# Attention tile reordered: output projection among the next tile's transposes, state products between them

### Which function is being tuned?

```python
def step(state, inp):
    qi, ki, vi = inp
    scores = jnp.einsum('bhid,bhjd->bhij', qi, ki) * diag_decay
    o = jnp.einsum('bhij,bhjv->bhiv', scores, vi) + jnp.einsum('bhid,bhdv->bhiv', qi * q_decay, state)
    state = block_decay * state + jnp.einsum('bhjd,bhjv->bhdv', ki * k_decay, vi)
    return (state, o)
...
qkv = x @ w_qkv.T
q, k, v = jnp.split(qkv, 3, axis=-1)
...
q = _lrpe(q, theta, offset=0)      # concat(x * cos, x * sin): head width 32 -> 64
k = _lrpe(k, theta, offset=0)
...
return y @ w_proj.T
...
x = _layernorm(x + _L0_attn_ref(x, L0_attn_w_qkv, L0_attn_w_proj, L0_attn_theta), axis=-1)
```

### What does the change do?

The order of the work in a tile changes on three engines; no operation is added or dropped, and GpSimd's order stays. On TensorE the output projection of tile t-1 now stands between transpose groups 1 and 2 of tile t, the product that updates the state stands between groups 3 and 4, and the state's part of the output stands between score groups 1 and 2. VectorE and ScalarE get orders that match: VectorE updates the state ahead of the score decays, and multiplies the state's part by its decay ahead of the rotations; ScalarE copies the normed tile's transposes after oH, and v at the head of the next tile. The last output projection follows the last tile. The bodies of the helpers `transposed`, `scores`, `evacuate` and `decay` are the loops' bodies of before, unchanged.

```diff
-            def attention(t, first, last):
-
-                for g in range(6):
...
+            def transposed(t, g):
+                which, h0 = g % 3, 8 * (g // 3)
...
+            def scores(t, g):
+                if g == 0:
...
+            def from_state(t):
                 pe.wait_ge(state_lo, t + 1)
                 pe.wait_ge(o_ready, t)
+                pe.wait_ge(evac_dve, t * 3 + 2)
...
+            def to_state(t):
                 pe.wait_ge(k_mul, t + 1)
...
-                if not last:
-                    proj(t + 1, 0, bank[0], q_ready)
-                if not first:
-                    pe.wait_ge(s_decayed, t * 4 + 4)
-                    xt_transposes(pe, t - 1, t - 1, hlA, bank[5])
-                if not last:
-                    pe.wait_ge(state_ready, t + 1)
-                    proj(t + 1, 1, bank[1], k_ready)
+
+            def from_chunk(t):
...
+
+            def out_proj(t):
+                pe.wait_ge(o_lo, t + 1)
+                o = (oH, oL)
+                three(bank[4][:, :], lambda a, k: o[a][:, k, :], lambda b, k: Wproj[:, b, k, :]).then_inc(y_ready, 1)
+
+            def attention(t, first, last):
+                transposed(t, 0)
+                transposed(t, 1)
+                if not first:
+                    out_proj(t - 1)
+                transposed(t, 2)
+                transposed(t, 3)
+                to_state(t)
+                transposed(t, 4)
+                transposed(t, 5)
+                scores(t, 0)
+                scores(t, 1)
+                from_state(t)
+                scores(t, 2)
+                scores(t, 3)
+                if not last:
+                    proj(t + 1, 0, bank[0], q_ready)
+                    pe.wait_ge(state_ready, t + 1)
+                    proj(t + 1, 1, bank[1], k_ready)
+                if not first:
+                    pe.wait_ge(s_decayed, t * 4 + 4)
+                    xt_transposes(pe, t - 1, t - 1, hlA, bank[5])
+                from_chunk(t)
                 if not last:
                     pe.wait_ge(q_mul, t + 2)
                     proj(t + 1, 2, bank[0], v_proj)
-                pe.wait_ge(o_lo, t + 1)
-                o = (oH, oL)
-                three(bank[4][:, :], lambda a, k: o[a][:, k, :], lambda b, k: Wproj[:, b, k, :]).then_inc(y_ready, 1)
 
             attention(0, True, False)
             with pe.Fori(1, NT - 1) as t:
                 attention(t, False, False)
             attention(NT - 1, False, True)
+            out_proj(NT - 1)
...
+            def evacuate(t, g):
+                dve.wait_ge(trans_ready, t * 6 + g + 1)
...
+            def decay(t, g):
+                dve.wait_ge(s_ready, t * 4 + g + 1)
...
+            def residual_a(t):
+                dve.wait_ge(y_ready, t + 1)
+                dve.scalar_tensor_tensor(resA, bank[4][:, :], 1 / WS, tile(t), ALU.mult, ALU.add).then_inc(r_ready, 1)
+
+            def norm_a(t):
+                dve.wait_ge(r_ready, t + 1)
+                ln_stats(resA, 0)
+
+            st = state.rearrange("p h d -> p (h d)")
+            ot = oT.rearrange("p a b -> p (a b)")
+
             def attention(t, first, last):
-                for g in (1, 3, 5):
-                    dve.wait_ge(trans_ready, t * 6 + g + 1)
-                    h0 = 8 * (g // 3)
-                    dst = (QA, QB, KA)[g % 3]
-                    dve.tensor_copy(dst[:, h0:h0 + 8, :].rearrange("p a b -> p (a b)"),
-                                    bank[3][:, :].bitcast(F16)).then_inc(evac_dve, 1)
+                evacuate(t, 1)
                 if not first:
-                    ln_apply(t - 1, tile(t - 1), resA, 0)
-                for g in range(4):
-                    dve.wait_ge(s_ready, t * 4 + g + 1)
-                    i = dve.tensor_tensor(Sd[:, 4 * g:4 * g + 4, :].rearrange("p a b -> p (a b)"), bank[4 + g % 2][:, :],
-                                          decT[:, 4 * g:4 * g + 4, :].rearrange("p a b -> p (a b)"), ALU.mult)
-                    i.then_inc(s_decayed, 1)
-
+                    residual_a(t - 1)
+                evacuate(t, 3)
+                if not first:
+                    norm_a(t - 1)
                 kp = keep[:, bass.ds(t, 1)]
                 own.did(dve.scalar_tensor_tensor(state, state, kp, decS.unsqueeze(2).to_broadcast([P, HEADS, HD]), ALU.mult, ALU.mult))
                 own.settle()
                 dve.wait_ge(kv_ready, t + 1)
-                st = state.rearrange("p h d -> p (h d)")
                 dve.scalar_tensor_tensor(st, bank[1][:, :], kp, st, ALU.mult, ALU.add).then_inc(state_ready, 1)
+                evacuate(t, 5)
+                decay(t, 0)
+                decay(t, 1)
+                if not first:
+                    ln_apply(t - 1, tile(t - 1), resA, 0)
+                decay(t, 2)
+                decay(t, 3)
                 dve.wait_ge(state_hi, t + 1)
                 dve.tensor_tensor(stateL, st, stateH, ALU.subtract).then_inc(state_lo, 1)
+                dve.wait_ge(inter_ready, t + 1)
+                own.did(dve.tensor_tensor(ot, bank[6][:, :], qdec.rearrange("p a b -> p (a b)"), ALU.mult))
                 if not last:
                     rotate(t + 1, 0)
                     rotate(t + 1, 1)
-                ot = oT.rearrange("p a b -> p (a b)")
-                dve.wait_ge(inter_ready, t + 1)
-                own.did(dve.tensor_tensor(ot, bank[6][:, :], qdec.rearrange("p a b -> p (a b)"), ALU.mult))
                 own.settle()
                 dve.wait_ge(pv_ready, t + 1)
                 dve.tensor_tensor(ot, ot, bank[7][:, :], ALU.add).then_inc(o_ready, 1)
                 dve.wait_ge(o_hi, t + 1)
                 dve.tensor_tensor(oL, oT, oH, ALU.subtract).then_inc(o_lo, 1)
-                dve.wait_ge(y_ready, t + 1)
-                dve.scalar_tensor_tensor(resA, bank[4][:, :], 1 / WS, tile(t), ALU.mult, ALU.add).then_inc(r_ready, 1)
-                dve.wait_ge(r_ready, t + 1)
-                ln_stats(resA, 0)
 
             attention(0, True, False)
             with own.loop(1, NT - 1, 3) as t:
                 attention(t, False, False)
             attention(NT - 1, False, True)
+            residual_a(NT - 1)
+            norm_a(NT - 1)
             ln_apply(NT - 1, tile(NT - 1), resA, 0)
             dve.wait_ge(b_raw, 16 * 3)
             dve.wait_ge(xt_trans, NT)
...
                 act.wait_ge(v_proj, t + 1)
                 copy(V, bank[0][:, :], 1 / WS).then_inc(v_ready, 1)
 
+            def evacuate(t, g):
+                act.wait_ge(trans_ready, t * 6 + g + 1)
+                h0 = 8 * (g // 3)
+                dst = (QA, QB, KA)[g % 3]
+                copy(dst[:, h0:h0 + 8, :].rearrange("p a b -> p (a b)"), bank[2][:, :].bitcast(F16)).then_inc(evac_act, 1)
+
             q_high(0)
             k_high(0)
-            v_copy(0)
 
             def attention(t, first, last):
-                for g in (0, 2, 4):
-                    act.wait_ge(trans_ready, t * 6 + g + 1)
-                    h0 = 8 * (g // 3)
-                    dst = (QA, QB, KA)[g % 3]
-                    copy(dst[:, h0:h0 + 8, :].rearrange("p a b -> p (a b)"), bank[2][:, :].bitcast(F16)).then_inc(evac_act, 1)
+                v_copy(t)
+                evacuate(t, 0)
+                evacuate(t, 2)
+                evacuate(t, 4)
+                act.wait_ge(state_ready, t + 1)
+                act.wait_ge(inter_ready, t + 1)
+                copy(stateH, state.rearrange("p h d -> p (h d)")).then_inc(state_hi, 1)
                 if not first:
                     act.wait_ge(x_new, t)
                     copy(hlA[:, 0, :], tile(t - 1)).then_inc(x_hi, 1)
-                act.wait_ge(state_ready, t + 1)
-                copy(stateH, state.rearrange("p h d -> p (h d)")).then_inc(state_hi, 1)
-                if not first:
-                    xt_copy(t - 1, t - 1, bank[5])
                 if not last:
                     q_high(t + 1)
                     k_high(t + 1)
                 act.wait_ge(o_ready, t + 1)
                 copy(oH.rearrange("p a b -> p (a b)"), oT.rearrange("p a b -> p (a b)")).then_inc(o_hi, 1)
-                if not last:
-                    v_copy(t + 1)
+                if not first:
+                    xt_copy(t - 1, t - 1, bank[5])
 
             attention(0, True, False)
             with act.Fori(1, NT - 1) as t:
```

More of the change, by code:

```diff
@@ new lines, in transposed @@
+            def transposed(t, g):
+                which, h0 = g % 3, 8 * (g // 3)
+                if g == 0:
+                    pe.wait_ge(q_split, t + 1)
+                if g == 2:
+                    pe.wait_ge(k_split, t + 1)
+                if g % 2 == 0:
+                    pe.wait_ge(evac_act, t * 3 + g // 2)
+                else:
+                    pe.wait_ge(evac_dve, t * 3 + g // 2)
+                d = bank[2 + g % 2][:, :].bitcast(F16)
+                for h in range(8):
+                    src = (QT[:, h0 + h, 0:P], QT[:, h0 + h, 64:192], KTk[:, h0 + h, :])[which]
```

(51 more changed lines are left out.)

### What does the profiler show before the change?

The page is one execution under the profiler, slowest core; times in us unless marked ns, Lnnn a source line. Parts: engine busy times, 40 slices in busy tenths (PEclk is TensorE's granted clock), DMA queues, the critical chain, the costliest instruction groups (busy, mean ns, idle before and its releaser), DMA issues.

```text
span 1811.4 us, 34481 instructions
## 1 busy us (share of the span) xinstructions
PE 1504.7 (83%) x11701; PEld 847.7 (47%) x11702; DVE 991.8 (55%) x1938; ACT 750.3 (41%) x1323; POOL 740.9 (41%) x671
## 2 busy tenths in 40 slices
PE   1288888888599999999999736998888999999990
PEld 0155555554244444444455422655555556565650
DVE  5756665665567666755358966433333334444436
ACT  4233343344454545454345532433333344444440
POOL 0133332333300101013445444556555676666654
PEclk9699999999799999999999857999999999999995
DMA  8100000000297767674110115789999997878868
GB/s 315 70 1 0 0 0 0 0 0 1 96 321 258 254 230 256 231 257 170 47 47 12 42 45 167 202 236 255 254 257 244 214 170 142 145 140 144 141 111 287
DMA packets 90521, 261.06 MB, mean 144 GB/s; under 512 B 14080, under 2 KB 14496, under 8 KB 85728
## 3 DMA queue, kind: packets, MB, share of 16 engines
q1 hardware_dynamic: 54848, 174.36, 28.0%
q0 software_dynamic: 35616, 85.99, 24.2%
HBM read 158.84 MB, written 101.47 MB: 144 GB/s over the span
## 4 chain that ended last, share of the span: by engine, by line
PE 58%; DVE 16%; DMA 13%; issue 5%; POOL 3%; ACT 3%; DVEq 0%; SPq 0%; ACTq 0%; POOLq 0%
PE bank L480 13%; PE bank L769 11%; DMA acc<-X,WA 10%; PE bank L790 6%; PE bank L586 6%; PE bank L609 6%; PE bank L592 5%; PE bank L760 3%; PE bank L546 2%; DVE ARENA L939 2%; PE bank L512 1%; PE bank L469 1%; ACT ARENA L1226 1%; DMA ARENA<-acc 1%; DVE ARENA L911 1%
## 5 line engine op out<-in xcount | busy, mean ns | idle before, releaser
L769 PE MATMUL bank<-ARENA,XT 128*128 x1908 | 367.2, 330 | 1.8 <-DVE XT L1188 1.8
L1587 POOL DMA_INDIRECT acc<-X,WA x159 | 252.6, 1588 | 189.1 <-ACT X L1226 144.6
L769 PEld LDWEIGHTS bank<-ARENA,XT 128*128 128x128 f16 x1908 | 181.7, 99 | 125.4 <-issue 11.1
L790 PE MATMUL bank<-ARENA,XT 128*128 x795 | 201.2, 384 | 25.8 <-issue 14.6
L1188 DVE COPY XT<-bank 128x1024 f16<-128x1024 f16 x159 | 109.8, 691 | 191.5 <-PE bank L760 153.7
L1226 ACT ACTIVATE ARENA<-ARENA 128x512 f16<-128x512 f32 (+1 forms) x144 | 109.3, 770 | 227.2 <-DVE ARENA L974 130.6
L480 PE MATMUL bank<-WA,XT 128*128 128x512 f16 (+1 forms) x768 | 141.4, 335 | 71.3 <-DVE WA L829 35.4
L1581 POOL DMA_INDIRECT XT<-x_rows,WA x159 | 157.2, 989 | 56.6 <-issue 35.6
L480 PE MATMUL bank<-XT,STG 128*128 128x512 f16 x640 | 149.7, 381 | 0.0
L1226 ACT ACTIVATE XT<-bank 128x384 f16<-128x384 f16 (+2 forms) x207 | 126.3, 610 | 51.9 <-PE bank L469 50.0
L1226 ACT ACTIVATE X<-bank 128x512 f32<-128x512 f32 x159 | 93.6, 589 | 120.8 <-DMA acc<-X,WA 94.0
(11 more groups left out here) (214 smaller groups left out, 2487.5 us busy)
## 6 DMA issues: line engine op xcount, KB each, us to landing
WA<-w_exp SPq DMA_DIRECT2D x64, 640.0 KB, 5.2
w_scratch<-WA SPq DMA_DIRECT2D x64, 640.0 KB, 3.9
ARENA<-w_scratch SPq DMA_DIRECT2D x32, 1280.0 KB
acc<-ARENA SPq DMA_DIRECT2D x18, 256.0 KB, 3.1
x_rows<-ARENA SPq DMA_DIRECT2D x17, 256.0 KB, 2.1
STG<-xT SPq DMA_DIRECT2D x8, 512.0 KB, 6.4
X<-x SPq DMA_DIRECT2D x1, 4096.0 KB, 16.2
ARENA<-wc SPq DMA_DIRECT2D x8, 512.0 KB, 6.1
```

Of the source, the lines that this page charges most:

```text
L769: mm = pe.matmul(d, xTb[k.u % 2][:, a * KD + kd, :], weights(sl, b, kd * 2 * DFF, 2 * DFF), start=(a, b, kd) == (0, 0, 0), stop=(a, b, kd) ...
L790: mm = pe.matmul(d, hT[k.u % 2][:, c, :], weights(sl, j, c0, DIM), start=n == 0, stop=n == 4)
L1587: pool.indirect_dma_start(acc[i % 2], bass.IndirectOffsetOnAxis(blkidx[:, i:i + 1], 0), yD[i % 4], None, compute_op=ALU.add).then_inc(y_ou ...
```

### How fast was the old version?

| what | value |
|---|---|
| time, median of 3 (lowest to highest) | 1809.09 us (1806.64 to 1809.96) |
| profiled execution: its own time / span of its trace | 1813.25 / 1811.4 us |
| TensorE busy / VectorE busy, share of the span | 83% / 55% |
| ScalarE busy / GpSimd busy, share of the span | 41% / 41% |
| 105 to 447 us (within the attention tiles): TensorE / VectorE / ScalarE / GpSimd busy | 284.7 / 204.4 / 134.5 / 118.1 of 342 us |
| granted TensorE clock in that stretch | 1.00 |

### Did it help?

The kernel now needs 4.2% less time.

| what | before | after |
|---|---|---|
| time, median | 1808.3 us | 1733.88 us (1728.17 to 1736.43) |
| ratio, 95% interval | | 0.9584 (0.9558 to 0.961) |
| profiled execution: span | 1811.4 us | 1733.3 us |
| one attention tile in the steady loop | 24.28 us | 19.32 us |
| TensorE idle in the loop | 57.3 of 342 us (105 to 447 us) | 0 of 266 us (105 to 371 us) |

The kernel became 74 us faster; the prediction was 1758 us with a range that began at 1742. These are the engine groups of TensorE in the changed kernel's loop, 105 to 371 us, that answer to the earlier trace rows; columns as there (busy, mean ns, idle before).

The account below looks back on a forecast made before the run. TensorE was taken to bound the attention tiles: of 4.1 us idle 1.4 stays, plus 0.7 of drain saved, makes 3.4 us a tile, 51 us over 15 intervals; 1809 - 51, about 1758 us, 8 in 10 between 1742 and 1777.

Parts of the forecast that it names:

- what bounds and where the gain comes from: Attention tiles: TensorE is the limit, no work is removed, and the whole gain is its idle time, 4.1 us a tile.
- The waits of the transposes for their copies: TensorE's transposes in a tile: their 1.4 us wait goes to about zero, filled by output projection and state product.
- oL's time: Output projection's wait for VectorE's oL, 2.00 us beside GpSimd: 16 transposes ahead shrink it from 1.7 to about 0.9 us.
- this case: oL finds a gap between two GpSimd subtractions, the projection waits for nothing, and 13 us more go: 1745 us.
- the scores' wait: TensorE's scores waiting for the decay, 0.95 us a tile: partly filled by the state's part of the output, 0.5 left.
- the drain: TensorE in each tile: each stop also costs 0.2 us, three or four stops fewer, some 0.7 us more gained.
- The rival: Attention tiles: oL held for GpSimd's decayed k, TensorE idle over 3 us, projection at half clock, 1828 us; slower: chance 0.03.

### Why the time came out below the range

**The cause.** TensorE works through a fixed order of matmuls in each attention tile, and the reordering removed all of its idle time there: 57.3 us of idle in 342 us of the loop before, none in 266 us after. A tile went from 24.28 to 19.32 us, 4.96 us less, which over 15 tiles is 74 us; the last output projection started 71 us earlier (461.24 against 390.11 us); the kernel went from 1808.3 to 1733.9 us. No operation was added or dropped, and the granted clock in the loop was 1.00 both times.

**Right: what bounds and where the gain comes from.** The prediction took TensorE's waits as the whole gain. The runs bear this out: with the output projection alone moved, 2.0 us of wait a tile stayed (0.8 before the projection, 0.7 before transposes, 0.5 before scores) and the kernel took 1770.4 us; with all moved none stayed. The waits of the transposes for their copies went, as forecast; with only the output projection put back at the tile's end they returned (1.2 us a tile) and the kernel took 1758.9 us.

**Wrong, the largest miss: oL's time.** The output projection waits for oL, the low half of the attention's output, a subtraction on VectorE. The prediction kept 0.9 us of this wait a tile, since it carried over that oL takes 2.00 us. In the changed loop oL takes 0.87 us. VectorE's oL and GpSimd's subtractions hardly ran side by side: before, oL was issued 0.66 us after GpSimd had begun the low half of k and ended 0.6 us after that was done. In the changed kernel oL comes 0.27 us before GpSimd begins that subtraction, and goes first. Two moves together bring it there. One puts VectorE's product of the state's part and its decay ahead of the two rotations. With this one instruction put back behind the rotations oL took 2.44 us, TensorE waited 0.80 us a tile and the kernel took 1745.6 us; oL was then issued 0.23 us behind GpSimd's start, so this move is worth 0.50 us of the 0.93 us between 0.66 behind and 0.27 ahead. The other puts the eight transposes of the normed tile behind projection k instead of ahead of it, so VectorE rotates k 0.44 us sooner after q (2.42 us after it with the product put back, 2.86 us before), while GpSimd's chain starts from the rotated q; this share is read from the traces and was not tried by itself. With oL delayed by one ScalarE copy instead, oL took 2.06 us, the wait was 0.95 us and the kernel 1749.6 us. With GpSimd made to wait for oL in the kernel before, oL took 0.69 us and a tile 1.31 us less, so oL's length is GpSimd's doing and not its own. The prediction named this case, at 1745 us, but left it out of its sum. The trace of before and the diff had the sizes: oL was 0.67 us late for its turn (246.91 against 246.24 us), the product that was moved out of its way takes 0.68 us, which alone would be a near tie, and eight transposes, one every 0.055 us, are another 0.44 us. The page "SBUF — State Buffer" of the Trainium skill, section "Who interferes with whom", says that a VectorE instruction with two SBUF inputs contends with a GpSimd instruction that reads SBUF, and that the order of issue decides which blocks. The traces agree, with 2.00 us beside GpSimd against 0.69 us for oL, and 2.58 us against 2.12 us for the subtraction that comes second.

**Wrong, the second miss: the scores' wait.** The prediction kept 0.5 us a tile before the third score group, on the grounds that VectorE copies a transpose group ahead of the decays. The wait was 0.0: in the trace that copy (L931) starts at 206.75 us, the decays (L936) at 207.35, and the third score group (L525) at 208.09, right behind the state's part of the output (L537):

```profile
206.75 0.68 DVE L931 COPY ARENA<-bank 128x1024 f16<-128x1024 f16 x1
...
207.35 1.28 DVE L936 TENSOR_TENSOR ARENA<-bank,ARENA 128x512 f32<-128x512 f32 x2
...
207.91 0.24 PE L537 MATMUL bank<-ARENA 128*32 128x128 f16 x4
...
208.09 0.23 PE L525 MATMUL bank<-ARENA 128*128 128x128 f16 x1
```

With the state's part put back behind the scores a wait of 0.5 us returned, a tile took 19.99 us and the kernel 1746.1 us. So those 0.57 us of matmuls cover it, with little to spare. The rest of the old 0.95 us went another way, which the prediction did not count: the wait was down to 0.5 us already when only the output projection was moved and the state's part stood at its old place. The norm's last step (0.54 us on VectorE) no longer stands ahead of the decays there, which is the likely reason; it was not moved by itself.

**A term a little small: the drain.** TensorE's idle time was 4.1 us a tile (57.3 us over 14 tiles), and the tile lost 4.96. The rest, 0.9 us, is what the stops cost beyond their idle time (the drain of the array); the prediction had 0.7 us for it, 0.2 us at each of three or four stops. Three runs had one kind of stop a tile and measure it. With oL delayed by the ScalarE copy a tile was 20.44 - 19.32 = 1.12 us longer at 0.95 us of wait, with VectorE's product put back 0.97 us at 0.80, with the state's part put back 0.67 us at 0.51: 0.16 or 0.17 us a stop (the runs with two to five stops a tile give 0.11 to 0.18). That is about a matmul's 0.22 us less the 0.055 us after which the next one begins in a row. The kernel before stopped 70 times in 14 tiles, five a tile (us in total, times, longest):

```profile
PE bank L480 <- DVE ARENA L939: 23.8, 14, 1.7
PE bank L528 <- DVE ARENA L917: 13.3, 14, 0.9
PE bank L512 <- DVE ARENA L911: 10.6, 27, 0.6
PE bank L512 <- ACT ARENA L1226: 9.6, 15, 0.7
```

Five stops at 0.17 us are 0.85 us, nearly all of it. So the size of a stop was about right and the count short, because two of the waits were to stay: this term follows from the first two misses. The three terms make up the miss: 0.9 + 0.5 + 0.2 = 1.6 us a tile, 24 us in 15 tiles, and 1758 - 24 = 1734 us.

**Did not happen: a slower clock.** The rival had TensorE idle for over 3 us in each tile and then at half the clock. In the event there was no idle time in the loop and the granted clock stayed at 1.00. The last output projection, behind the loop, gained some 2.5 us: it took 2.76 us after 2.27 us of idle, at a granted clock of 1.00 (the 2.4 GHz level), where before it took 5.30 us after 3.48 us of idle, at 0.50 (1.2 GHz). The clock over that projection, before and then after, is the third figure from the right:

```profile
461.30:466.50 5.20, 5.20 (x12) 1.58 (x12) 0.00 (x0) 0.00 (x0) 0.00 (x0) 0.50 0.00 0
```

```profile
390.10:392.80 2.70, 2.69 (x12) 1.09 (x12) 0.00 (x0) 0.14 (x1) 0.00 (x0) 1.00 0.00 0
```

**What stays open.** The move of the normed tile's transposes was not tried by itself. The gains of the parts do not add up one by one: moving the projection is worth 2.58 us a tile on the kernel before and 1.57 us on the changed one. The state product's place between the transposes was not tried by itself; what it is worth is in the remaining difference (24.28 - 20.89 = 3.39 us a tile for all moves but the projection's), together with oL, the scores and the normed tile's transposes.

### What carries over to other kernels?

When the busiest engine runs a fixed order and stops for copies of its own results, put independent work of its own between the producer and the consumer; the gain is the idle time plus what each stop costs beyond it, here 0.16 or 0.17 us. Before carrying a duration over to a new order, look at why it is long: one that was stretched by an instruction on a neighbouring engine can change with half a microsecond of shift: issued 0.27 us ahead of GpSimd's start oL took 0.86 us, issued 0.23 us behind it 2.44 us. And count every move in the diff, since the small ones set who comes first. Where VectorE (two SBUF inputs) and GpSimd share a stretch, let the instruction that the bottleneck waits for be issued first, by its place in the order or by a semaphore.

### Not expected of the hardware

A VectorE instruction that waited on a running GpSimd one went ahead of GpSimd's next: in the changed kernel oL was issued in the last 0.3 us of the low half of q, and the low half of k, next in GpSimd's queue, grew from 2.13 to 2.58 us. What the second one lost depended on how much of the first was left: oL, issued 0.02, 0.23 and 0.66 us after GpSimd's start, took 2.65, 2.44 and 2.00 us against 0.69 alone; GpSimd's subtraction or product, second to oL, lost about 0.45 us (2.35 against 1.90 for the decayed k). Even a GpSimd sum of one element per partition shows it, 0.67 us beside VectorE's product of state and decay, 0.19 us in the kernel before, where nothing of the kind ran beside it:

```profile
205.20 0.75 DVE L959 SCALAR_TENSOR_TENSOR ARENA<-ARENA,small 128x512 f32<-128x512 f32 x1
205.33 0.67 POOL L1507 TENSOR_TENSOR rstd<-mv,mhalf 128x1 f32<-128x1 f32 x1 [2.47 <-DVE mv L856]
```

VectorE instructions with one input in PSUM were not stretched beside GpSimd: the sum ahead of oL (L979) took 0.69 us in the midst of the low half of q, and 0.69 us with GpSimd idle at the last tile.
